# Spline layer: both silu steps first, kept weight tiles shared by two engines, softmax rows and maxima deferred

### Which function is being tuned?

```python
def _L0_gnn_ref(h, W, a, base_w, spline_w, edge_index):
    HW = h @ W
    row, col = edge_index[0], edge_index[1]
    s = HW @ a[:OUT_F, 0]
    t = HW @ a[OUT_F:, 0]
    e = jax.nn.leaky_relu(s[row] + t[col], negative_slope=0.2)
    m = jax.ops.segment_max(e, row, num_segments=N_NODES)
    ex = jnp.exp(e - m[row])
    den = jax.ops.segment_sum(ex, row, num_segments=N_NODES)
    agg = jax.ops.segment_sum((ex / den[row])[:, None] * h[col], row, num_segments=N_NODES)
    basis = _b_splines(agg, grid)          # 8 cubic B-splines of each element of agg
    return jax.nn.silu(agg) @ base_w.T + jnp.einsum('nip,oip->no', basis, spline_w)

x = _layernorm(x + _L0_gnn_ref(x, ...), axis=-1)
x = _layernorm(x + _L1_gnn_ref(x, ...), axis=-1)   # segment sum, two-layer MLP, batch norm
```

### What was edited?

Four things change. The three rounds of maxima are re-ordered: round 0 no longer waits behind the turned counts of the last block, rounds 1 and 2 are finished and applied while the softmax steps run, and two of three early low parts of x move behind the first weights. The first two weight turns of the spline layer are done ahead of the last two softmax steps, and raw weights 2 and 3 are loaded when 25 and 29 of the 30 softmax steps are done (before: all 30). In pass 1 both silu duos come first (steps 0 to 3), and the start of the layer is written out by hand in place of the pipeline's own lead-in. Of the 26 kept tiles, by the code, VectorE copies 19 and ScalarE the 7 with q % 4 == 3 (before: VectorE all 26).

```diff
-DUO_ORDER = ([(0, SILU)] + [(it, k) for it in (0, 1) for k in range(PAIRS)] +
-             [(2, SILU)] + [(it, k) for it in (2, 3) for k in range(PAIRS)] +
+DUO_ORDER = ([(0, SILU), (2, SILU)] + [(it, k) for it in range(FT) for k in range(PAIRS)] +
              [(2, SILU)] + [(it, k) for it in (1, 2, 3) for k in range(PAIRS)] +
              [(0, SILU)] + [(0, k) for k in range(PAIRS)])
-FIRST_KEPT = 2 + NS
-KEPT = STEPS - FIRST_KEPT
+KEPT_STEPS = (2, 3) + tuple(range(4 + NS, STEPS))
+KEPT = len(KEPT_STEPS)
+KEPT_BY_ACT = tuple(q for q in KEPT_STEPS if q % 4 == 3)
...
+def grown(slot_of_growth, lead):
+    return lambda slot: lead + (slot >= slot_of_growth)
...
-            sp.wait_ge(p_used, CH * J)
+            sp.wait_ge(p_used, CH * J - 5)
             load_raw(2)
+            sp.wait_ge(p_used, CH * J - 1)
             load_raw(3)
...  ScalarE, softmax
-            copy_counts(act, J - 1, 1)
             take_largest(0)
+            copy_counts(act, J - 1, 1).then_inc(last_copied, 1)
             take_last(0)
-            take_last(1)
             take_largest(1)
-            take_last(2)
-            take_largest(2)
...
-                    act.wait_ge(row_ready, len(ROUNDS) if c else 1)
+                    act.wait_ge(row_ready, c + 1)
...
+            def late_takes(q):
+                if q in (0, 1):
+                    take_last(q + 1)
+                if q == LATE_LARGEST:
+                    take_largest(2)
-            pipeline(CH * J, (0, take_chunk), (1, high_part), (2, x_high_late), (3, exponentials))
+            pipeline(CH * J, (0, take_chunk), (1, high_part), (2, x_high_late), (3, exponentials), (3, late_takes))
...  ScalarE, spline
+                if q in KEPT_BY_ACT:
+                    act.activation(kept_weight(q), turned_weight(q), ACT.Copy).then_inc(w_kept_act, 1)
...
             weight_high(0)
             take_sums(CH - 1, range(2, FT))
+            weight_high(1)
+            centre(2)
+            distance(2)
+            square(1)
+            basis_high(1)
+            weight_high(2)
+            clip(2)
+            square(2)
+            weight_high(3)
...
-            pipeline(2 * DUOS, (0, lambda d: weight_high(2 * d + 1)), (1, skip_first(basis_high)), (4, distance),
-                     (3, skip_first(square)), (0, lambda d: weight_high(2 * d + 2) if 2 * d + 2 < Q else None),
-                     (4, clip), (5, centre), (0, between_duos))
+            pipeline(2 * DUOS, (0, starting_at(2, lambda d: weight_high(2 * d + 1))), (1, starting_at(2, basis_high)),
+                     (grown(7, 3), starting_at(3, distance)), (grown(9, 2), starting_at(3, square)),
+                     (0, starting_at(1, lambda d: weight_high(2 * d + 2) if 2 * d + 2 < Q else None)),
+                     (grown(8, 3), starting_at(3, clip)), (grown(6, 4), starting_at(3, centre)), (0, between_duos))
...  VectorE, softmax
             largest_z(1)
+            x_low_part(0)
             softmax_rows(0)
-            largest_z(2)
...
-            for j in range(EARLY_X):
-                x_low_part(j)
             pipeline(CH * J, (2, merge), (1, low_part), (2, weigh),
-                     (2, lambda q: softmax_rows((3, 5).index(q) + 1) if q in (3, 5) else None),
+                     (2, lambda q: x_low_part(q + 1) if q + 1 < EARLY_X else None),
+                     (2, lambda q: largest_z(2) if q == 1 else None),
+                     (2, lambda q: softmax_rows((4, 8).index(q) + 1) if q in (4, 8) else None),
...  VectorE, spline
-                if FIRST_KEPT <= q < STEPS:
+                if q in KEPT_STEPS and q not in KEPT_BY_ACT:
                     dve.tensor_copy(kept_weight(q), turned_weight(q)).then_inc(w_kept, 1)
...
-            weight_low(0)
-            basis_low(0)
+            basis_low(0)
+            take_last_sum(0)
+            weight_low(0)
+            take_last_sum(1)
+            dve.wait_ge(agg_ready, (CH - 1) * FT)
+            position(0)
+            weight_low(1)
+            basis_low(1)
+            weight_low(2)
+            keep_weight(2)
+            cube(2)
+            weight_low(3)
+            fold(2)
+            part_pair(2)
+            keep_weight(3)
...
+            pipeline(2 * DUOS, (0, first_half_added), (0, starting_at(2, lambda d: weight_low(2 * d + 1))),
+                     (0, starting_at(2, lambda d: keep_weight(2 * d + 1))), (1, starting_at(2, basis_low)),
+                     (2, starting_at(3, cube)), (2, starting_at(3, fold)),
+                     (0, starting_at(1, lambda d: weight_low(2 * d + 2) if d < 2 * DUOS - 1 else None)),
+                     (2, starting_at(3, part_pair)), (0, starting_at(1, lambda d: keep_weight(2 * d + 2))),
...  TensorE
-            turn_round(pe, LAST_BANKS[0], 0).then_inc(last_turned, 1)
-            spread_largest(0)
-            turn_round(pe, LAST_BANKS[1], 1).then_inc(last_turned, 1)
-            turn_round(pe, LAST_BANKS[2], 2).then_inc(last_turned, 1)
-            spread_largest(1)
-            spread_largest(2)
+            spread_largest(0)
+            pe.wait_ge(last_staged, 1)
+            pe.wait_ge(side_taken, side("z_row", 0))
+            turn_round(pe, LAST_BANKS[0], 0).then_inc(last_turned, 1)
+            spread_largest(1)
+            turn_round(pe, LAST_BANKS[1], 1).then_inc(last_turned, 1)
+            pe.wait_ge(last_copied, 1)
+            turn_round(pe, LAST_BANKS[2], 2).then_inc(last_turned, 1)
...
-            pe.wait_ge(zm_row, len(ROUNDS))
-            pe.wait_ge(last_taken, len(ROUNDS))
+            pe.wait_ge(zm_row, 2)
...
+                if q == 1:
+                    spread_largest(2)
+                if q == CH * J - 2:
+                    turn_weight(0)
+                    turn_weight(1)
...
-            pe.wait_ge(den_read, CH - 1)
-            turn_weight(0)
-            turn_weight(1)
```

More of the change, by code:

```diff
@@ L40 @@
 NB = 16
-SHARED_FROM, SHARED_EVERY, SHARED_AHEAD = 15, 4, 6
+SHARED_FROM, SHARED_EVERY, SHARED_AHEAD = 15, 4, 12
 CB = 42
@@ L161, in __init__ @@
         self.staged = sem(kind + "_staged")
+def grown(slot_of_growth, lead):
+    return lambda slot: lead + (slot >= slot_of_growth)
 def pipeline(steps, *parts):
[L168 to L171, removed]
+    leads = [lead if callable(lead) else (lambda slot, lead=lead: lead) for lead, _ in parts]
+    done = [0] * len(parts)
+    for slot in range(-max(lead(0) for lead in leads), steps):
+        for n, (_, part) in enumerate(parts):
+            while done[n] < min(steps, slot + leads[n](slot) + 1):
+                part(done[n])
+                done[n] += 1
 def gnn_kernel(nc, x, src, dst, W0, a0, base_w, spline_w, W1, b1, W2, b2, gamma, beta, out):
@@ L242, in gnn_kernel @@
             [("w2f", [128, FT, F], F32), ("a1", [128, FT, W], F32)])
-        (t_b, covered, wk, ek, ph, pl, dist_b, clip_b, wh0, w1f, a1h, a1l, ch1, wide_parts, ch0) = region(
+        (wk, ek, ph, pl, dist_b, clip_b, wh0, w1f, a1h, a1l, ch1, wide_parts, ch0) = region(
             "place_3", 20128,
-            [("t_b", [P, NP], F32), ("covered", [P, 2, HW], F32)],
             [("wk", [P, 5, W], F32), ("ek", [P, 3, W], F32), ("ph", [P, 2, W], R32),
@@ L267, in gnn_kernel @@
             [("x1_parts", [P, 2, 2, HALF, F], R32)])
-        (key, key_all, hi_of, start_of, off_start, viol, wab, agg, zt) = region(
+        (key, key_all, hi_of, start_of, off_start, viol, wab, t_b, covered, agg, zt) = region(
             "place_6", 20096,
             [("key", [P, KC], F32), ("key_all", [P, KC], F32), ("hi_of", [P, KC], F32),
-             ("start_of", [P, KC], F32), ("off_start", [P, KC], F32), ("viol", [P, 4], F32), ("wab", [P, 2, F], F32)],
+             ("start_of", [P, KC], F32), ("off_start", [P, KC], F32), ("viol", [P, 4], F32), ("wab", [P, 2, F], F32),
+             ("t_b", [P, NP], F32), ("covered", [P, 2, HW], F32)],
             [("agg", [128, FT, NP], F32)],
@@ L325, in gnn_kernel @@
         last_pen = sem("last_pen")
+        last_copied = sem("last_copied")
         last_staged = sem("last_staged")
@@ L362, in gnn_kernel @@
         w_kept = sem("w_kept")
+        w_kept_act = sem("w_kept_act")
         reload_in = sem("reload_in")
@@ L463, in gnn_kernel @@
         DEN_BANKS = (4, 5, 4)
-        LAST_BANKS = (0, 1, 2)
+        LAST_BANKS = (6, 7, 5)
+        LARGEST_BANKS = (0, 1, 6)
+        LATE_LARGEST = 4
         PASS_BANKS = ((0, 1, 2, 3, 4), (7, 0, 1, 2, 3))
@@ L513, in scale_tile, with starting_at @@
                               ALU.subtract, ALU.mult).then_inc(ready, 1)
-        def skip_first(part):
-            return lambda d: part(d) if d else None
+        def starting_at(first, part):
+            return lambda d: part(d) if d >= first else None
         def is_silu(d):
@@ L746, in take_largest @@
                 act.wait_ge(side_ready, side("z_row", r) + 1)
-                act.activation(zm_b[:, lo * P:hi * P], ps[0:P, side_bank("z_row", r), 0:(hi - lo) * P], ACT.Copy)\
```

(44 more changed lines are left out.)

### What does the profiler show before the change?

How to read it: one execution, slowest core, us unless ns; L and a number is a source line. 1 busy time by engine, 2 the same in 40 slices (tenths; PEclk the granted TensorE clock), 3 DMA queues, 4 the chain that set the end, 5 groups by cost and what they waited for, 6 DMA issues and landing times.

```text
span 619.5 us, 7966 instructions
## 1 busy us (share of the span) xinstructions
PE 550.9 (89%) x2819; PEld 462.3 (75%) x2819; DVE 467.2 (75%) x995; ACT 424.3 (68%) x652; POOL 7.1 (1%) x27
## 2 busy tenths in 40 slices
PE   5678676699999579999999999999999989999992
PEld 2435453589999468888778867777888889999992
DVE  6999988787877478898999799999789372303166
ACT  2498998567675987778776779997984274425353
POOL 2000000000000000000000000000000020000000
PEclk9988977799999979999999999999999999999997
DMA  8100000610000610000000130000002010000005
GB/s 235 10 2 1 2 0 2 256 50 1 2 0 1 256 51 0 1 0 1 2 0 2 56 115 1 1 0 2 2 0 69 10 59 1 2 0 3 0 1 165
DMA packets 12430, 21.04 MB, mean 34 GB/s; under 512 B 2550, under 2 KB 5792, under 8 KB 12389
## 3 DMA queue, kind: packets, MB, share of 16 engines
q1 hardware_dynamic: 12389, 20.51, 10.4%
HBM read 17.95 MB, written 2.56 MB: 33 GB/s over the span
## 4 chain that ended last, share of the span: by engine, by line
PE 69%; DVE 16%; ACT 10%; issue 3%; DMA 1%; ACTq 0%; SPq 0%; DVEq 0%
PE ps L1700 11%; PE ps L1702 11%; PE ps L1701 11%; PE ps L1660 4%; PE ps L1662 4%; PE ps L1661 4%; PE ps L1735 4%; PE ps L1736 4%; PE ps L1675 3%; PE ps L1748 3%; PE ps L1750 3%; PE ps L1749 3%; DVE weighed L1063 2%; DVE oh_key L1075 2%; ACT pen L427 2%
## 5 line engine op out<-in xcount | busy, mean ns | idle before, releaser
L1700 PE MATMUL ps<-wh,bh 128*125 128x512 f32 x360 | 147.3, 409 | 11.6 <-DVE wl L1273 7.8
L1702 PE MATMUL ps<-wh,bl 128*125 128x512 f32 x360 | 142.5, 396 | 0.0
L1701 PE MATMUL ps<-wl,bh 128*125 128x512 f32 x360 | 142.3, 395 | 0.0
L1700 PEld LDWEIGHTS ps<-wh,bh 128*125 128x125 f32 x360 | 67.2, 187 | 28.5 <-DVE wl L1273 9.9
L1702 PEld LDWEIGHTS ps<-wh,bl 128*125 128x125 f32 x360 | 67.2, 187 | 17.1
L1701 PEld LDWEIGHTS ps<-wl,bh 128*125 128x125 f32 x360 | 67.3, 187 | 14.4
L1550 PE MATMUL ps<-oh_key,oh_src 125*128 125x230 f16 (+24 forms) x315 | 57.0, 301 | 20.5 <-ACT oh_src L695 13.8
L840 ACT ACTIVATE wh<-ps 128x512 fp32r<-128x512 f32 x46 | 27.5, 598 | 50.0 <-PE ps L1702 48.6
L1550 PEld LDWEIGHTS ps<-oh_key,oh_src 125*128 125x128 f16 x315 | 28.4, 113 | 40.4 <-DVE oh_key L1075 31.6
L1283 DVE TENSOR_TENSOR bl<-duo,bh 128x1250 fp32r<-128x1250 f32 x36 | 52.3, 1452 | 0.9 <-ACT bh L848 0.9
L1273 DVE TENSOR_TENSOR wl<-ps,wh 128x512 fp32r<-128x512 f32 x46 | 31.5, 685 | 25.5 <-ACT wh L840 25.3
(11 more groups left out here) (188 smaller groups left out, 1131.4 us busy)
## 6 DMA issues: line engine op xcount, KB each, us to landing
raw<-in_L_gnn_spline_w SPq DMA_DIRECT2D x5, 2048.0 KB, 8.5
x_f<-in_x SPq DMA_DIRECT2D x1, 2240.0 KB
out<-x_f SPq DMA_DIRECT2D x4, 448.0 KB
base<-in_L_gnn_base_w SPq DMA_DIRECT2D x6, 256.0 KB, 8.8
w_st<-in_L_gnn_W SPq DMA_DIRECT2D x1, 1024.0 KB, 6.4
w1f<-in_L_gnn_W SPq DMA_DIRECT2D x1, 1024.0 KB, 5.0
w2f<-in_L_gnn_W SPq DMA_DIRECT2D x1, 1024.0 KB, 5.1
out<-x_f SPq DMA_DIRECT2D x2, 224.0 KB
```

The source lines that it names most:

```text
L1700: pe.matmul(o, high, wh[q % 2][:, :], start=start, stop=False)
L1701: pe.matmul(o, high, wl[q % 2][:, :], start=False, stop=False)
L1702: last = pe.matmul(o, low, wh[q % 2][:, :], start=False, stop=stop)
```

### What were the times without the change?

| what | value |
|---|---|
| the profiled execution | 621.26 us |
| its span | 619.5 us |
| PE, DVE, ACT busy | 550.9, 467.2, 424.3 us |
| PE in the chain that ended last | 69% |
| last product of the softmax stage issued | 204.90 us |
| first product of the spline layer (step 0) | 208.84 us |
| `bl` (basis_low), 128x1250, mean | 1452 ns |
| cube `duo`, 128x1250, mean | 1452 ns |
| square `duo`, 128x1250, mean | 1237 ns |
| `bh` (basis_high), mean | 1243 ns |
| `wl` (weight_low), mean | 685 ns |
| `wh` (weight_high), mean | 598 ns |

### Did it help?

The edit hardly moved the run time (-0.39%).

The changed kernel took 619.72 us (median of 8 runs, 617.88 to 621.0), the kernel before 621.99 us (8 runs, 621.16 to 622.56). The ratio is 0.9961, with a 95% interval of 0.9949 to 0.9974: faster by 2.3 us, where 6.5 us were forecast. The profiled execution took 618.48 us, its span is 616.7 us.

What follows compares the result with a forecast made beforehand. TensorE was taken to bound the kernel once a stage runs (busy 106.95 of 108 us in pass 1). Softmax start 2.2 us plus spline start 4.3 us made 6.5 us, so 615.5 us, between 611 and 619.5.

Steps and rivals of the forecast that it cites:

- the softmax start: Start of the softmax stage: deferring rounds 1 and 2 removes a wait before the exponentials, winning 2.2 us.
- the start of the spline layer: First steps of the spline layer: earlier step 0 and four silu steps win 4.3 us net, turns paid.
- Pass 2 stays as it is: Pass 2 of the spline layer: no change in its time was forecast.
- all on the path: Softmax start: all 2.2 us won there shorten the kernel, since TensorE is full behind it.
- A wait of about 3 us: Softmax start: exponentials wait for the last round's maxima after round 0's rows are ready; about 3 us goes.
- The new wait: Before step 4 of the spline layer: about 4 us of new waiting, too short to drop the clock.
- The clock's cost: Spline start, after the old 7.5 us wait: 4 us run at clock 0.50, costing about 2 us more.
- The two turns: Two turns put into the softmax stage for the spline layer: they cost 1 us there.
- 4 us or a little more: Spline start: the net gain written for its terms, entered in the sum as 4.3 us.
- the wait of 7.5 us: Spline start: TensorE waits 7.5 us for the third low weight, as ScalarE writes three duos' lead-in before weight 1.
- The kept copies: Kept tiles moved to ScalarE: they give nothing, as TensorE is full and VectorE isn't the limit in pass 1.
- The other side: Mid-pass: ScalarE falls behind half a microsecond per duo, and the kernel takes 624 us; slower was given 0.06.

### Why was the prediction wrong: the start held, pass 2 did not?

**The main cause.** 619.7 us were measured where 615.5 us were forecast, because pass 2 loses 4.4 us that were not forecast at all. The rest of the sum came out near its total, but not by its terms: in the two traces the softmax start won 0.3 us (2.2 forecast), the start of the spline layer 7.7 us (4.3 forecast), and pass 1 lost 0.8 us (nothing forecast). With pass 2 that makes 2.8 us, against 2.3 us in the medians and 6.5 us forecast.

What pass 2 loses comes from one order. The change also reorders VectorE's queue: in each slot the low part of basis d+1 now stands ahead of the cube of duo d+2 (a duo is the pair of basis functions made together). With that order alone put back in pass 2 the changed kernel took 616.56 us, 5.0 us under the kernel before, and with that order alone put into the kernel before it took 625.19 us instead of 621.57 us. Steps 36 to 62 of the layer take 93.8 us before, 98.2 us after, 93.7 us with the order put back and 97.7 us with it put into the kernel before. The chain, as the waits of the trace have it: VectorE stands still for ScalarE's high part (2.2 us in all), the cube comes later, ScalarE's next clip waits for it (8.2 us instead of 0.6), its next high part and high weight come later, and VectorE's low weight reaches TensorE late (TensorE waits 2.1 us for it instead of 0.3, its weight loads 6.4 instead of 1.6). How the loss divides between the first wait and the return through the clip was not separated.

**"Pass 2 stays as it is" was the step that failed.** Pass 2 was put at nothing with no reason of its own; the forecast had TensorE as the limit of every stage once it runs, read from pass 1 (106.95 of 108 us). But pass 2 mostly reuses kept tiles, without turns: a step takes 3.5 us there and 3.9 us in pass 1, while the work of ScalarE and VectorE on a basis stays the same. In pass 2 of the kernel before, 372 to 412 us, VectorE was busy for 38.44 of 40 us with TensorE at 40 of 40: there was almost no slack for a changed order. Pass 1, where the same order stands, lost less: the lead of the changed kernel goes from 7.96 to 7.19 us between steps 4 and 35. That the slack makes this difference is argued from these shares and was not tested.

**The softmax start was expected to win 2.2 us, all on the path.** The first product did come 2.36 us earlier, but the agreement is partly luck. A wait of about 3 us behind the rows of round 0 was to go; in the kernel before it was 2.1 us (rows ready at 113.76 us, first exponential at 115.89), and 0.8 us came from something that the sum didn't have: these rows were ready at 112.92 us, as TensorE spreads their maxima ahead of the turned counts (from 108.54 us instead of 109.24). And the lead was 0.30 us at step 10. The wrong part was "all on the path": the deferred maxima and rows fall on VectorE in the first steps, and TensorE waits 2.7 us for low parts of x there, where it waited 0.7. Putting the low parts ahead of the rows brought 1.2 us back at step 10 and nothing to the kernel (619.46 us).

**The start of the spline layer was expected to win 4.3 us, the cost of the two turns taken off, and won 7.7.** Each term was near. Step 0 was to start 2 us sooner, and it came 1.8 us behind the last softmax product instead of 3.9. Step 4 was put about 20 us behind the end of the softmax stage, and it came 20.9 us behind its last product (226.34 - 205.46). The new wait was put at 4 us and was 3.2. The clock's cost was put at 2 us, and step 1, which ran at half clock, took 5.95 us before against 3.96 after. The two turns were put at 1 us and cost 0.9. But 2 + 7.5 + 2 - 4 - 1 is 6.5 us, not the "4 us or a little more" that was written. With the sum done rightly the forecast would have been 8.7 us in all, and further off: the slip hid part of the loss in pass 2. With the measured terms, 2.2 + 7.5 + 2.0 - 3.2 - 0.9 is 7.6 us, and the traces show 7.7. One reading was off too: the wait of 7.5 us was put down to the third low weight, but it stands before step 1 and is for the second, weight 1. The reason given for it, that ScalarE writes the lead-in ahead of weight 1, fits the second.

**What makes that gain.** Rounding weight 1 ahead of the lead-in was not enough alone: in the kernel before it left 620.85 against 621.53 us, with the wait moved from step 1 to step 2 (5.4 us) and the clock falling all the same in the one trace of it. In the changed kernel steps 0 to 3, four silu steps, give TensorE 15.6 us of products (207.22 to 222.8) while the first spline basis is made. That these four steps make the gain is argued from this: the second silu duo was not tried without the rest of the change.

**The clock was said to hold in the new wait.** It did in three of the five profiled executions with this start: in the changed kernel (1.00 in and after the 3.2 us), with VectorE's old order put back in pass 2, and with all copies by VectorE. With the low parts of x moved forward it was 0.66 in the 4 us from 226 us, after a wait that was 3.2 us as well, and with cube and fold put ahead of the low part in pass 2 it was 0.57 over 6.7 us. Two of these five kernels differ only in VectorE's order of pass 2, which comes 130 us later, and one kept the clock where the other lost it. So the change doesn't decide it. The same shows in the wait of 2.7 us before step 0: behind it the clock was 1.00 from 209.7 to 213.0 us in the kernel before, and 0.50 with weight 1 moved forward, where TensorE's work up to there is the same. Each fall costs: step 4 took 5.6 and 6.6 us in the two that fell, 4.0 us in the changed kernel. The timed runs spread with the clock as well: with cube and fold ahead of the low part, two took 614.56 and 614.94 us at a mean granted clock of 0.959 and 0.956, two took 618.3 and 619.16 us at 0.949 and 0.952. The Trainium skill, "TensorE: Matmul & The Clock Gate", section "What's actually happening", says that the number of products run at the lower clock, before it rises at a kernel's start, differs between runs of one kernel. The traces here are of waits in mid-kernel and agree as far as they go: nearly the same code kept 2.4 GHz in some executions and fell to 1.2 GHz in others.

**The kept copies were said to give nothing**, and no run speaks against it: with all 26 by VectorE the kernel took 618.36 us, and its ratio to the kernel before (0.995) is within the interval of the changed kernel's. The other side, ScalarE falling behind duo after duo in mid-pass, came in pass 1 at most in part (0.8 us of lead lost). In pass 2 ScalarE did fall behind, but through VectorE's order and not through its shallower lead or its copies: with VectorE's old order the loss is gone though both stay, and with the new order it is there in the kernel before, which has neither.

### What carries over to other kernels?

When two engines hand a tile back and forth, the order inside each queue is a cost of its own: put an operation that needs nothing fresh between the request and its answer. Judge a reordering in the stage with the least slack, not where it was made: here the start of the layer won 7.7 us, and the same edit's order lost 4.4 us of it 130 us later. And add up a list of terms once more before the total is written.

### What did the hardware show beyond that?

On VectorE the low part and the operation behind it, which doesn't use it, overlap a little in the profile, and the cube and its fold, which uses it, don't. Low part to cube: 366.21 to 367.58, 1.37 us apart with a duration of 1.46. Cube to its fold: 367.58 to 369.07, 1.49 us apart with the same duration. In the kernel before the same fold stood behind the low part and followed it by 1.37 us (373.30 to 374.67). So it costs this fold 0.12 us to stand right behind the cube that it needs. The Trainium skill, "Perfetto Trace Analysis", section "DVE / Act Engine Instruction (TENSOR_ADD, Activation, etc)", has the next instruction fetch once the one before has finished executing, and the reported end come later, when the writes are acknowledged; the 0.09 us overlap of low part and cube agrees.
